# Recombination of a Strassen-Winograd product's last block: six of seven sums move from VectorE to TensorE

**Trace summary.** One profiled execution on the slowest core, in us unless ns is written; L12 is line 12 of the kernel. 1 busy time (PEld: TensorE's weight loads), 2 busy tenths in 40 slices (PEclk: granted clock), 3 DMA queues, 4 the chain that ended last, 5 costly groups with the idle time before them and its releaser, 6 DMA issues.

```text
span 289.8 us, 4017 instructions
## 1 busy us (share of the span) xinstructions
PE 275.2 (95%) x1500; PEld 165.2 (57%) x1500; DVE 228.2 (79%) x403; ACT 178.7 (62%) x151; POOL 61.5 (21%) x163
## 2 busy tenths in 40 slices
PE   8899879999998999999999999999999999999990
PEld 8676537767766695444444444444444444478870
DVE  2725777767684959779978979997889999799896
ACT  2557596779739775577656776565875577585110
POOL 1476648658200020000011000100100000200000
PEclk9999979999999999999999999999999999999996
DMA  7994043142442599899999999999999999992122
GB/s 273 425 414 196 0 145 105 43 145 93 199 145 60 232 330 380 319 406 415 423 403 367 403 424 393 395 399 390 336 421 425 414 393 404 413 374 115 70 76 74
DMA packets 14404, 82.86 MB, mean 286 GB/s; under 512 B 1776, under 2 KB 2288, under 8 KB 6192
## 3 DMA queue, kind: packets, MB, share of 16 engines
q1 hardware_dynamic: 11520, 72.88, 64.2%
q0 software_dynamic: 2576, 8.67, 7.8%
q10 hardware_dynamic: 288, 1.05, 0.9%
HBM read 78.38 MB, written 4.21 MB: 285 GB/s over the span
## 4 chain that ended last, share of the span: by engine, by line
PE 62%; DVE 11%; ACT 10%; POOL 10%; issue 4%; DMA 2%; DVEq 0%; ACTq 0%; POOLq 0%
PE bank L753 56%; PE bank L732 4%; ACT mask L384 3%; ACT xs L353 2%; DVE moments L440 2%; DMA xs<-x_nat 2%; POOL newton_b L300 2%; ACT ops L368 2%; ACT xs L373 2%; POOL guess L293 2%; PE bank L708 1%; DVE h_t L473 1%; ACT parts L362 1%; POOL newton_a L297 1%; POOL newton_a L303 1%
## 5 line engine op out<-in xcount | busy, mean ns | idle before, releaser
L753 PE MATMUL bank<-mask,ops 128*128 128x512 f16 (+1 forms) x896 | 170.5, 352 | 0.0
L384 ACT ACTIVATE mask<-raw,steep_bias 128x2048 f16<-128x2048 int32 x64 | 125.4, 1997 | 46.0 <-PE bank L753 37.3
L753 PEld LDWEIGHTS bank<-mask,ops 128*128 128x128 f16 x896 | 87.4, 98 | 81.7 <-issue 0.6
L708 PE MATMUL bank<-h_t,w_all 128*128 128x512 f32 x64 | 31.2, 631 | 3.9 <-ACT parts L362 3.9
L494 DVE TENSOR_TENSOR mask<-mask 128x1024 f16<-128x1024 f16 x32 | 22.0, 688 | 15.0 <-ACT mask L384 15.0
L699 PE MATMUL bank<-w_all,h_t 128*128 128x256 f32 x128 | 29.2, 381 | 0.9 <-DVE h_t L473 0.6
L353 ACT ACTIVATE xs<-xs,shift,rstd 128x256 f32<-128x256 f32 x32 | 16.6, 589 | 17.9 <-POOL shift L308 15.9
L699 PEld LDWEIGHTS bank<-w_all,h_t 128*128 128x128 f32 x128 | 23.8, 190 | 6.0 <-DVE h_t L473 2.2
L732 PE MATMUL bank<-mask,ops 128*128 128x256 f16 x224 | 25.4, 273 | 0.0
L488 DVE TENSOR_TENSOR ops<-parts,ops 128x1792 f16<-128x1792 f32 x8 | 16.2, 2028 | 11.4 <-ACT ops L368 11.2
L732 PEld LDWEIGHTS bank<-mask,ops 128*128 128x128 f16 x224 | 21.9, 98 | 5.2 <-issue 2.9
(11 more groups left out here) (106 smaller groups left out, 197.3 us busy)
## 6 DMA issues: line engine op xcount, KB each, us to landing
raw<-adj_t SPq DMA_DIRECT2D x64, 1024.0 KB, 8.0
xs<-x_nat SPq DMA_DIRECT2D x8, 512.0 KB, 10.0
parts<-x_t POOLq DMA_DIRECT2D x3, 1024.0 KB, 8.7
out<-parts POOLq DMA_DIRECT2D x8, 256.0 KB, 6.9
h_t<-rd_dram POOLq DMA_DIRECT2D x3, 512.0 KB, 8.0
out<-parts SPq DMA_DIRECT2D x4, 256.0 KB, 2.1
mask<-w_own ACTq DMA_DIRECT2D x1, 515.0 KB, 7.5
mask<-w_near ACTq DMA_DIRECT2D x1, 512.0 KB, 5.1
```

The lines of the kernel that those rows point to most:

```text
L384: nc.scalar.activation(mask[:, u % RING, A11:A22 + 1, s * COLS:(s + 1) * COLS], raw[:, step % RAWS, :].rearrange("p (q n) -> p q n", q=4), ...
L708: last = nc.tensor.matmul(s_bank(g, half)[:, :], ws[:, c, half * P:(half + 1) * P], h_t[:, g % 2, c, :], start=(c == 0), stop=(c == KC - 1))
L753: last = nc.tensor.matmul(product_out(b, p), ops[:, o, t, part, :], mask[:, u % RING, slot, left:left + WIDTHS[b]], start=(t == 0 and part ...
```

**Starting point.**

| What | Value |
|---|---|
| Time, median of 3 runs | 292.53 us (291.87 to 292.64) |
| The profiled execution's own time | 291.64 us |
| Its span | 289.8 us |
| PE busy | 275.2 us (95%) |
| DVE busy | 228.2 us (79%) |
| ACT busy | 178.7 us (62%) |
| Mean granted TensorE clock | 0.986 |

**Task.**

```python
h = jnp.maximum(_layernorm(x, axis=-1), 0.0)
mask = (adj > 0).astype(x.dtype)
deg = jnp.sum(mask, axis=1, keepdims=True)
agg = mask @ h / jnp.maximum(deg, 1.0)
self_f = h @ W_self + b_self
nb_f = agg @ W_nb + b_nb
out = jnp.concatenate([self_f, nb_f], axis=-1) @ W_comb + b_comb
x = x + jax.nn.relu(out)
```

**Modification.** In the last block, ScalarE copies P1, the sum P1+P6 (u2), the sum u2+P7 (u3), P5 and the spread inverse degrees from PSUM to SBUF. TensorE adds such a copy into the bank of another product by a matmul with the identity as its stationary operand, in f32, with `start=False`: P1 into P6 and P2, u2 into P7 and P3, u3 into P4, P5 into P3. VectorE makes only the sum u3+P5 and reads the other three quarters' sums straight from PSUM in `add_self`. The first half of P2 now stands ahead of the product that spreads the inverse degrees. The diff, with declarations of semaphores and a repeated line left out:

```diff
...
         rdeg_wide = h_t[:, 0]
         x_last = h_t[:, 1].rearrange("p c n -> p (c n)").rearrange("p (h e n) -> p h e n", h=2, e=2)
         spread = xs[:, 0, 0:COLS]
+        p5_last = xs[:, 0, COLS:COLS + HALF]
+        rdeg_last = xs[:, 1, 0:COLS]
 
         def comb(b, i):
             if b == BLOCKS - 1:
-                return comb_last[:, i - 1, :]
+                return p5_last if i == 5 else comb_last[:, i - 1, :]
             return comb_wide[:, i - 1, 0:WIDTHS[b]]
 
         def x_out(b):
             return x_last if b == BLOCKS - 1 else x_wide[:, :, :, 0:WIDTHS[b]]
 
         def rdeg_of(b, side):
-            return misc[:, side * HALF:(side + 1) * HALF] if b == BLOCKS - 1 else rdeg_wide[:, side, 0:WIDTHS[b]]
+            return rdeg_last[:, side * HALF:(side + 1) * HALF] if b == BLOCKS - 1 else rdeg_wide[:, side, 0:WIDTHS[b]]
 
         def quarter(b, side, half):
             return comb(b, ((1, 3), (2, 4))[side][half])
...
                 for b in range(BLOCKS - 1):
                     if u == FIRST[b + 1] + 1 and b == 0 or u == FIRST[b + 1] and b > 0:
                         take_p1(b)
+            b = BLOCKS - 1
+            take_p1(b)
+            act.wait_ge(product_done[P6], BLOCKS)
+            nc.scalar.copy(comb(b, 3), product_out(b, P6)).then_inc(u2_held, 1)
+            act.wait_ge(product_done[P7], BLOCKS)
+            nc.scalar.copy(comb(b, 2), product_out(b, P7)).then_inc(u3_held, 1)
             act.wait_ge(rdeg_ready, BLOCKS)
             act.wait_ge(zero_ready, 1)
             act.wait_ge(ident_ready, 1)
-            act.wait_ge(pre_ready, 4)
+            act.wait_ge(pre_ready, 8)
             for c in range(4):
-                last = nc.scalar.activation(spread[:, c * P:(c + 1) * P], ident[:], ACT.Relu, bias=zero_col[:, 0:1], scale=rdeg[:, c:c + 1])
+                last = nc.scalar.activation(spread[:, c * P:(c + 1) * P], ident[:], ACT.Relu, bias=zero_col[:, 0:1],
+                                            scale=rdeg[:, c:c + 1])
             last.then_inc(diag_ready, 1)
-            take_p1(BLOCKS - 1)
+            act.wait_ge(product_done[P5], BLOCKS)
+            nc.scalar.copy(comb(b, 5), product_out(b, P5)).then_inc(p5_held, 1)
+            act.wait_ge(rd_last_in_psum, 1)
+            nc.scalar.copy(rdeg_last, misc[:, :]).then_inc(rd_last_ready, 1)
 
         @block.vector
         def _(dve):
...
             def add_self(b, k):
                 side, half = QUARTERS[k]
                 c = quarter(b, side, half)
+                summed = c
                 if b == BLOCKS - 1:
                     dve.wait_ge(rd_last_ready, 1)
+                    if k == 0:
+                        dve.wait_ge(c22_ready, BLOCKS)
+                    elif k == 3:
+                        dve.wait_ge(unit_done, UNITS)
+                    else:
+                        dve.wait_ge(product_done[P2 if k == 1 else P4], BLOCKS)
+                    if k > 0:
+                        summed = product_out(b, (P2, P4, P3)[k - 1])
                 else:
                     dve.wait_ge(rd_landed, 16 * (b + 1))
-                dve.wait_ge((c22_ready, c11_ready, c21_ready, c12_ready)[k], b + 1)
-                nc.vector.scalar_tensor_tensor(out=c, in0=c, scalar=unscale_col[:, 0:1], in1=rdeg_of(b, side),
+                    dve.wait_ge((c22_ready, c11_ready, c21_ready, c12_ready)[k], b + 1)
+                nc.vector.scalar_tensor_tensor(out=c, in0=summed, scalar=unscale_col[:, 0:1], in1=rdeg_of(b, side),
                                                op0=ALU.mult, op1=ALU.mult).then_inc(scaled_ready, 1)
                 dve.wait_ge(scaled_ready, 4 * b + k + 1)
                 nc.vector.tensor_tensor(wide(c), wide(c), own(b, side, half), ALU.add).then_inc(pre_ready, 1)
...
             for k in range(2, 4):
                 add_self(BLOCKS - 2, k)
                 finish(BLOCKS - 2, k)
-            combine_shared(b)
-            add_self(b, 0)
-            finish(b, 0)
-            combine_11(b)
-            add_self(b, 1)
-            finish(b, 1)
-            combine_21(b)
-            add_self(b, 2)
-            finish(b, 2)
-            combine_12(b)
-            add_self(b, 3)
-            finish(b, 3)
+            dve.wait_ge(u3_held, 1)
+            dve.wait_ge(p5_held, 1)
+            nc.vector.tensor_tensor(comb(b, 4), comb(b, 5), comb(b, 2), ALU.add).then_inc(c22_ready, 1)
+            for k in range(4):
+                add_self(b, k)
+                finish(b, k)
 
         @block.tensor
         def _(pe):
...
                     for part in range(2):
                         last = nc.tensor.matmul(product_out(b, p), ops[:, o, t, part, :],
                                                 mask[:, u % RING, slot, left:left + WIDTHS[b]],
-                                                start=(t == 0 and part == 0), stop=(t == PAIRS - 1 and part == 1))
+                                                start=(t == 0 and part == 0),
+                                                stop=(t == PAIRS - 1 and part == 1
+                                                      and (b < BLOCKS - 1 or p in (P1, P5, P3))))
+                if b == BLOCKS - 1 and final and p not in (P1, P5, P3):
+                    return
                 if p == P3:
                     last.then_inc(unit_done, 1)
                 elif final:
                     last.then_inc(product_done[p], 1)
+
+            def add_held(p, held, stop):
+                return nc.tensor.matmul(product_out(BLOCKS - 1, p), ident[:], comb(BLOCKS - 1, held),
+                                        start=False, stop=stop)
 
             def degrees(b):
                 pe.wait_ge(pair_counted, LAST[b] + 1)
...
             product(u, P6)
             pe.wait_ge(s2_ready, v + 1)
             product(v, P6)
+            pe.wait_ge(p1_ready, BLOCKS)
+            add_held(P6, 1, True).then_inc(product_done[P6], 1)
             pe.wait_ge(s3_ready, v + 1)
             product(u, P7)
             product(v, P7)
+            pe.wait_ge(u2_held, 1)
+            add_held(P7, 3, True).then_inc(product_done[P7], 1)
             degrees(BLOCKS - 1)
             pe.wait_ge(s1_ready, v + 1)
             product(u, P5)
             product(v, P5)
+            product(u, P2)
             pe.wait_ge(diag_ready, 1)
-            nc.tensor.matmul(misc[:, :], ones[:], spread, start=True, stop=True).then_inc(rd_last_ready, 1)
-            product(u, P2)
+            nc.tensor.matmul(misc[:, :], ones[:], spread, start=True, stop=True).then_inc(rd_last_in_psum, 1)
             product(v, P2)
+            add_held(P2, 1, True).then_inc(product_done[P2], 1)
             product(u, P4)
             product(v, P4)
+            pe.wait_ge(u3_held, 1)
+            add_held(P4, 2, True).then_inc(product_done[P4], 1)
             pe.wait_ge(s4_ready, v + 1)
             product(u, P3)
+            add_held(P3, 3, False)
+            pe.wait_ge(p5_held, 1)
+            add_held(P3, 5, False)
             product(v, P3)
```

More of the change, by code:

```diff
@@ L170, in gnn_kernel @@
         rd_last_ready = sem("rd_last_ready")
+        rd_last_in_psum = sem("rd_last_in_psum")
         stored = sem("stored")
@@ L231, in gnn_kernel @@
         u3_ready = sem("u3_ready")
+        u2_held = sem("u2_held")
+        u3_held = sem("u3_held")
+        p5_held = sem("p5_held")
         u4_ready = sem("u4_ready")
```

**Estimate beforehand.** VectorE was taken to bound the kernel where the change acts, TensorE to set the end afterwards. The last quarter ends 1.3 us sooner, less 0.1 us for handovers: 292.53 - 1.2 = 291.3 us, range 290.8 to 292.2 us.

**Effect.** Run time went down by 0.68%.

The changed kernel took 290.14 us (median of 8 runs, 289.44 to 291.33), the kernel before in the same comparison 292.1 us (8 runs, 291.87 to 292.64). The ratio is 0.9932, with a 95% interval from 0.9916 to 0.9948: a gain of 1.96 us, between 1.5 and 2.4 us by the interval. The forecast was 291.3 us, in a range from 290.8 to 292.2 us.

The account below looks back on a forecast made before the run.

Parts of the forecast that it names:

- VectorE bounds the end before the change: Last block: VectorE works without a pause from 278.76 to 287.70 us, while TensorE has ended at 282.58 us.
- three shared sums: VectorE's sums at the start of its last chain, from 278.76 us, said to take 1.73 us together.
- TensorE sets the end after it: End of the changed kernel: TensorE ends near 284.9 us, VectorE's first three quarters near 284.4 us, before P3 is whole.
- Two adds push VectorE's start back by 0.9 us, and ScalarE's copies come in time: Two adds ahead of the degree sums move VectorE's start to 279.7 us; ScalarE's copies land before they are asked for.
- An add costs 0.46 us, six 2.7 us: TensorE's six f32 identity products of 256 columns, priced from 64 existing f32 products that cost 29.2 us.
- The rival feared: On TensorE, isolated f32 adds show both records, 0.76 us each; time 293.0 us; chance of slower 0.06.
- The wait that the moved half of P2 takes away is worth 0.4 us: TensorE's idle 0.38 us before the degree product should go, because half of P2 stands ahead of that wait.
- Handover and last quarter: VectorE's last quarter needs 1.47 us and ends near 286.4 us, 1.3 us sooner; 0.1 us taken off for handovers.

**Why the prediction was right in direction and too high in time.**

The time fell because six of VectorE's seven sums at the end of the kernel went to TensorE. They had taken 2.80 us of VectorE's last chain. VectorE gives back 0.87 us of that by starting its sums later, behind two of the new adds, and 0.32 us, from start to start, by waiting for TensorE's last product (0.25 us of it shows as idle time). The rest is the gain: from the start of the last but one unit's mask sums on VectorE to the end (the last stretch) the kernel needs 27.3 us instead of 28.9 us, in four profiles of the changed kernel and two of the kernel before that agree within 0.06 us. That is 1.6 us, and nothing in the 179.8 us ahead of it moved. VectorE had waited for nothing in that chain before; now TensorE sets the end.

Point by point:

- **VectorE bounds the end before the change: right.** Moving the half of P2 alone freed 0.65 us of TensorE, and the kernel took 292.70 us against 292.46 us. The forecast's "three shared sums" are four; their 1.73 us are right, and its sum does not use the count.
- **TensorE sets the end after it: right.** Two more adds ahead of the last product cost 0.81 us; bringing the degree sums forward, and with them VectorE's start, left the last stretch at 27.28 us.
- **Two adds push VectorE's start back by 0.9 us, and ScalarE's copies come in time: right.** The start moved by 0.87 us, counted from the start of the last stretch, and no row of the changed kernel shows VectorE or TensorE idle for a copy there.
- **An add costs 0.46 us, six 2.7 us: slightly too high.** The forecast divided the busy time of the kernel's other 256-column f32 products by their number. From start to start an add takes 0.43 to 0.44 us, six 2.6 us: 0.1 us of the miss. The Trainium skill (FP8 and Floating Point Precision, TensorE Precision Notes) states that true FP32 takes four passes through the array; the trace agrees, with 0.435 us against 0.109 us for a product of 256 columns in f16. The rival feared, 0.76 us an add with both records exposed, did not occur.
- **The wait that the moved half of P2 takes away is worth 0.4 us: this is the step that failed.** The row showed 0.38 us of idle time. With the whole of P2 put back behind the product that spreads the degrees, the kernel took 291.54 us against 290.97 us, and its last stretch was 0.63 us longer. The next matmul could have started 0.16 us before the modelled end from which the row counts, and the f32 product after the wait took 0.1 us longer: 0.24 us of the miss. Without this move the change would have gained about 1.0 us (27.92 us against 28.9 us), and the move alone gained nothing: it pays only once TensorE sets the end.
- **Handover and last quarter: right.** 0.1 us was taken off; from TensorE's end to VectorE's start it is 0.12 us. The quarter took 1.48 us, forecast 1.47 us.

With both terms put right the gain is 1.2 + 0.24 + 0.1, about 1.55 us, against the 1.6 us of the profiles. The forecast would then have been 292.53 - 1.55, about 291.0 us: still inside the range, and close to the 290.94 to 290.97 us that the changed kernel took in three later comparisons. So the mis-sized wait is the fault in the mechanism, but it is not what put 290.14 us below the range. That came from the number the sum started from and from a range too narrow for the way whole times differ. The forecast started from 292.53 us, the median of three runs, while those three and five more had a median of 292.1 us: 0.43 us. And in that comparison the gain was 1.96 us, about 0.36 us more than the last stretch gave; repeated, it was 1.51, 2.10 and 1.57 us, and the interval of each of the four holds 1.6 us. That the later times lie so near to 291.0 us is in part luck: the kernel before took 292.46 and 292.54 us in two of those three comparisons, close to the forecast's starting value.

The part of the kernel that can carry such differences is the one ahead of 81 us: its end lay anywhere from 81.14 to 82.66 us over fourteen profiles, and at 81.14 and 81.98 us for the kernel before itself, while the 179.8 us after it stayed within 0.1 us. The profiled execution that the forecast was read from was a quick one, 291.64 us with that end at 81.14 us. The two latest ends go with a granted clock of 0.50 (1.2 GHz) from 16 to 18 us, where a group of f32 products took 5.38 instead of 3.69 us; for the rest the cause stays open. That the 0.36 us of the first comparison lie ahead of 81 us is inferred from this wander, not measured run by run. The range, 0.5 us on its lower side, left no room for it.

**What to carry to other kernels.**

When work moves from the engine that sets the end to one that has room, price it by start-to-start distances on both, and stop where the two stand level: here six adds left VectorE waiting only 0.25 us, and making them nearly free (one column each) gave 0.93 us where TensorE saved 1.7 us. Four adds were better than six here: with the degree sums brought forward, one sum given back to VectorE and one made by GpSimd, the last stretch fell by another 0.8 us (290.49 and 290.04 us, against 290.94 and 290.97 us for the changed kernel beside them). A wait in a row of matmuls is worth what the work behind it loses, 0.64 us here, not the 0.38 us of idle time behind a modelled end, and it is worth that only where TensorE sets the end. Where a gain is under 1%, cut the span at instructions that the change does not touch: the last stretch repeated within 0.06 us, whole times of one kernel differed by 0.8 us between comparisons.

**What the runs showed of the hardware that was not expected.**

An addition on GpSimd (128x256 in f32, 1.00 us) beside one on VectorE stretched the latter from 0.43 to 0.83 us; it ended 0.28 us after GpSimd's (280.59 and 280.31 us). The Trainium skill (SBUF — State Buffer, Who interferes with whom) states that a VectorE instruction with two inputs in SBUF contends with a GpSimd instruction that reads SBUF; the trace agrees, both inputs of that addition being in SBUF. The VectorE instruction that was already running when GpSimd's started, with two inputs in SBUF too, kept its usual 0.48 us.

Alternating f16 and f32 products cost TensorE nothing at the change: an f32 add of 256 columns among f16 products took 0.43 us from start to start, and the f16 products around it 0.109 us each (1.75 us for sixteen, 279.67 to 281.42 us).

In two of fourteen profiles the granted TensorE clock stood at 0.50 from 16 to 18 us, in the middle of a group of f32 products that started after 0.36 us of idle time. The group took 5.38 us there and 3.69 us in the twelve others, which had the same idle time and a clock of 1.00 from 0 to 20 us.
